# First graph layer: four chunks per TensorE turn, a ring of eight weight tiles, one buffer of destination factors

**Profile.** How to read it: one execution, slowest core, us unless ns; L and a number is a source line. 1 busy time by engine, 2 the same in 40 slices (tenths; PEclk the granted TensorE clock), 3 DMA queues, 4 the chain that set the end, 5 groups by cost and what they waited for, 6 DMA issues and landing times. The chain is left out here.

```text
span 5039.1 us, 80987 instructions
## 1 busy us (share of the span) xinstructions
PE 4772.5 (95%) x25172; PEld 2381.3 (47%) x25172; DVE 4275.7 (85%) x3135; ACT 4025.3 (80%) x6846; POOL 2888.0 (57%) x3471
## 2 busy tenths in 40 slices
PE   6699999999999999999999999399999999999998
PEld 5122222222222222222222222288888888888887
DVE  5799999999999999999999999377777777777775
ACT  3688888888888898889889888477777777777775
POOL 0789999899899899899899988100000000000001
PEclk9899999999999999999999999699999999999999
DMA  8765555556455555555555543698888888888883
GB/s 205 125 111 98 105 101 109 96 101 114 90 108 107 95 109 102 97 109 98 106 101 105 109 93 72 122 194 163 165 161 154 165 162 162 162 164 165 159 159 63
DMA packets 616538, 628.47 MB, mean 125 GB/s; under 512 B 27648, under 2 KB 603776, under 8 KB 616064
## 3 DMA queue, kind: packets, MB, share of 16 engines
q1 hardware_dynamic: 616064, 622.60, 65.6%
HBM read 605.55 MB, written 16.92 MB: 124 GB/s over the span
## 5 line engine op out<-in xcount | busy, mean ns | idle before, releaser
L783 DVE SCALAR_TENSOR_TENSOR l_W<-l_W,l_gT 128x2048 f32<-128x2048 f32 x1024 | 2286.8, 2268 | 27.9 <-ACT l_W L908 19.7
L1018 PE MATMUL l_acc<-l_W,V 128*64 128x512 f32 x8192 | 1954.1, 608 | 114.9 <-DVE l_W L783 46.5
L1313 PE MATMUL l_acc<-l_x,l_w 128*128 128x257 f32 x8192 | 1782.1, 381 | 45.0 <-DMA l_x<-x_dram 35.1
L1313 PEld LDWEIGHTS l_acc<-l_x,l_w 128*128 128x128 f32 x8192 | 1559.0, 190 | 268.1 <-issue 37.6
L835 POOL TENSOR_SCALAR l_W<-l_ab,fac_t 128x512 f32<-128x512 f32 x2048 | 1386.5, 694 | 123.2 <-PE l_den L1025 118.8
L908 ACT ACTIVATE l_W<-l_ab,fac_t 128x512 f32<-128x512 f32 x2048 | 1316.4, 710 | 160.1 <-PE l_den L1025 157.4
L1018 PEld LDWEIGHTS l_acc<-l_W,V 128*64 128x64 f32 x8192 | 522.2, 137 | 1485.6 <-issue 832.5
L841 POOL TENSOR_TENSOR adj_ring<-adj_ring,l_shown 128x1024 f32<-128x1024 f32 x512 | 1099.1, 2147 | 91.6 <-ACT adj_ring L920 91.6
L1276 ACT ACTIVATE l_w<-l_at,neg_bound,hv 128x512 f32<-128x512 f32 x1024 | 777.7, 806 | 465.5 <-PE l_acc L1313 452.3
L1214 DVE SCALAR_TENSOR_TENSOR l_w<-l_at,l_w 128x1024 f32<-128x1024 f32 x512 | 624.4, 1219 | 455.4 <-ACT l_w L1276 454.3
L1025 PE MATMUL l_den<-l_W,fac_z 128*32 128x512 f32 x8192 | 984.7, 598 | 0.0
(11 more groups left out here) (115 smaller groups left out, 1206.4 us busy)
## 6 DMA issues: line engine op xcount, KB each, us to landing
adj_ring<-in_adj_dram SPq DMA_DIRECT2D x1024, 512.0 KB, 9.0
f_first<-in_adj_dram SPq DMA_DIRECT2D x32, 512.0 KB, 7.3
l_ab<-a_dram SPq DMA_DIRECT2D x64, 256.0 KB, 6.1
f_x_in<-in_x_dram SPq DMA_DIRECT2D x64, 128.0 KB, 4.5
E<-in_x_dram SPq DMA_DIRECT2D x64, 128.0 KB, 10.7
x_dram<-l_y SPq DMA_DIRECT2D x64, 128.0 KB, 1.8
l_x<-x_dram SPq DMA_DIRECT2D x16, 512.0 KB, 16.1
l_xn<-x_dram SPq DMA_DIRECT2D x16, 512.0 KB, 11.3
```

The lines of the kernel that those rows point to most:

```text
L783: dve.scalar_tensor_tensor(out=w, in0=w, scalar=1.0, in1=g.unsqueeze(1).to_broadcast([P, H, SUP]), op0=ALU.max, op1=ALU.mult).then_inc(w_m ...
L1018: last = pe.matmul(acc[h // 2][half, :], V[:, c, h, :], W[:, c % WR, h, :], start=(c == 0), stop=(c == T - 1))
L1313: mm = pe.matmul(acc[b][it][:, 0:D + 1], w[:, g % RING, h * SUP + it * P:h * SUP + (it + 1) * P], X1[:, c, :], start=(c == 0), stop=(c == ...
```

**Timings so far.**

| | before |
|---|---|
| time, median of 3 runs (lowest to highest) | 5037.66 us (5030.51 to 5038.61) |
| profiled execution: its time, span of its profile | 5041.02 us, 5039.1 us |
| TensorE (PE) busy | 4772.5 us, 95% |
| VectorE (DVE) busy | 4275.7 us, 85% |
| ScalarE (ACT) busy | 4025.3 us, 80% |
| GpSimd (POOL) busy | 2888.0 us, 57% |
| mean granted TensorE clock | 0.98 of full speed |

**Reference program.**

```python
def _L0_gnn_ref(h, adj_bias, W, a):
    Wh = (h @ W).reshape(n, H, D)
    a_i, a_j = (a[:, :D], a[:, D:])
    e_i = jnp.einsum('nhd,hd->nh', Wh, a_i)
    e_j = jnp.einsum('nhd,hd->nh', Wh, a_j)
    e = jax.nn.leaky_relu(e_i[:, None, :] + e_j[None, :, :], NEG_SLOPE)
    mask = (adj_bias == 0.0)[:, :, None]
    e = e + adj_bias[:, :, None]
    e = jnp.where(mask, -jnp.inf, e)
    ...
    alpha = jax.nn.softmax(e, axis=1)
    out = jnp.einsum('ijh,jhd->ihd', alpha, Wh).reshape(n, H * D)
    return jax.nn.elu(out)
...
x = _layernorm(x + _L0_gnn_ref(x, adj, L0_gnn_W, L0_gnn_a), axis=-1)
x = _layernorm(x + _L1_gnn_ref(x, adj, L1_gnn_H_v), axis=-1)
```

**Change tried.** The ring has eight slots. TensorE takes four chunks at a time, numerators of all four and then denominators of all four. The destination factors have one buffer, which is loaded head by head at the end of a supertile, each head when its last reader is done. The loops of SyncE, GpSimd and ScalarE have one supertile in the body. ScalarE copies the numerators of the previous supertile before chunk 4 and the denominators before chunk 7 (before: chunks 2 and 3). The scratch for dynamic DMA goes from 1024 to 64.

```diff
-WR = 6
+WR = 8
...
-        ab = sb("ab", [P, 2, H, SUP])
+        ab = sb("ab", [P, H, SUP])
...
-        ab_loaded = [sem(f"ab_loaded{b}") for b in range(2)]
+        ab_loaded = [sem(f"ab_loaded{h}") for h in range(H)]
...
-        SUMS_AT = (T % WR if T % WR else WR) - 2
+        PC = 4
+        SUMS_AT = WR - PC
...
-            def load_ab(s, b):
-                gate(sp, at_act, (s - 1) * T, sp_passed)
-                gate(sp, at_pool, (s - 1) * T, sp_passed)
+            def load_ab(s):
                 for h in range(H):
-                    sp.dma_start(ab[:, b, h, :], sh.a_dram[h:h + 1, bass.ds(s * SUP, SUP)].to_broadcast([P, SUP])
-                                 ).then_inc(ab_loaded[b], 16)
+                    if h == H - 1:
+                        gate(sp, at_pool, s * T, sp_passed)
+                    elif h >= HA:
+                        gate(sp, ab_freed, s, sp_passed)
+                    elif h == HA - 1:
+                        gate(sp, at_act, s * T, sp_passed)
+                    else:
+                        gate(sp, ab_used, (s - 1) * (HA - 1) + h + 1, sp_passed)
+                    sp.dma_start(ab[:, h, :], sh.a_dram[h:h + 1, bass.ds(s * SUP, SUP)].to_broadcast([P, SUP])
+                                 ).then_inc(ab_loaded[h], 16)
...
-                    if c == 2 * TOP_AT + 7 and not last:
-                        load_ab(s + 1, 1 - b)
...
+                if not last:
+                    load_ab(s + 1)
...
-            def outer(s, b, c):
-                if c == 0:
-                    need(act, ab_loaded[b], (s - b) * (8 * H) + 16 * H)
+            def outer(s, c):
                 need(act, mm_done, done_before(s, c))
                 for h in range(HA):
-                    last = act.activation(W[:, c % WR, h, :], ab[:, b, h, :], ACT.Copy, scale=F.t[:, c, h:h + 1])
+                    if c == 0:
+                        need(act, ab_loaded[h], s * 16 + 16)
+                    last = act.activation(W[:, c % WR, h, :], ab[:, h, :], ACT.Copy, scale=F.t[:, c, h:h + 1])
+                    if c == T - 1 and h < HA - 1:
+                        last.then_inc(ab_used, 1)
...
-                    if c == SUMS_AT + 1 and not first:
+                    if c == SUMS_AT + PC - 1 and not first:
                         copy_denominators(s - 1)
...
-            halves(act, body)
+            body(0, True, False)
+            with act.Fori(1, NS - 1) as s:
+                body(s, False, False)
+            body(NS - 1, False, True)
...
-            def products(s, g):
-                for c in (2 * g, 2 * g + 1):
+            def products(s, n):
+                chunks = range(PC * n, PC * n + PC)
+                for c in chunks:
                     need(pe, w_made, s * T + (c + 1))
...
-                for c in (2 * g, 2 * g + 1):
+                for c in chunks:
                     if c == 0:
                         need(pe, sums_copied, s * 3)
...
-    nc = _bacc.Bacc("TRN2", target_bir_lowering=False, num_devices=1, dynamic_dma_scratch_size=1024)
+    nc = _bacc.Bacc("TRN2", target_bir_lowering=False, num_devices=1, dynamic_dma_scratch_size=64)
```

More of the change, by code:

```diff
@@ L670, in fast_layer0 @@
         top_made, top_stored, tops_loaded, grown_made = sem("top_made"), sem("top_stored"), sem("tops_loaded"), sem("grown_made")
-        ab_loaded = [sem(f"ab_loaded{b}") for b in range(2)]
-        sums_copied, pool_passed = sem("sums_copied"), sem("pool_passed")
+        ab_loaded = [sem(f"ab_loaded{h}") for h in range(H)]
+        ab_used, ab_freed, sums_copied, pool_passed = sem("ab_used"), sem("ab_freed"), sem("sums_copied"), sem("pool_passed")
         nums_done = sem("nums_done")
@@ L698, in when @@
             return (c - start) // STEP if c >= start and (c - start) % STEP == 0 and (c - start) // STEP < IT else None
[L700 to L708, removed]
         @block.sync
@@ L735, in store_x1, with body @@
                 sp.dma_start(sh.x1_dram[bass.ds(s * SUP + it * P, P), :], y[:, it % 2, :]).then_inc(x1_stored[it % 2], 16)
-            def body(s, b, first, last):
+            def body(s, first, last):
                 for c in range(T):
@@ L752, in body @@
                             load_window(sp, R, adj, 0, w, R.loaded1)
+                if not last:
+                    load_ab(s + 1)
             for i in range(2):
                 sp.sem_inc(x1_stored[i], 16)
-            load_ab(0, 0)
+            load_ab(0)
             load_window(sp, R, adj, 0, 1, R.loaded0)
             load_window(sp, R, adj, 0, 2, R.loaded0)
-            halves(sp, body)
+            body(0, True, False)
+            with sp.Fori(1, NS - 1) as s:
+                body(s, False, False)
+            body(NS - 1, False, True)
             for it in range(IT):
@@ L829, in _ @@
         def _(pool):
-            def outer(s, b, c):
-                if c == 0:
-                    gate(pool, ab_loaded[b], (s - b) * (8 * H) + 16 * H, pool_passed)
+            def outer(s, c):
                 gate(pool, mm_done, done_before(s, c), pool_passed)
                 for h in range(HA, H):
-                    last = pool.tensor_scalar(W[:, c % WR, h, :], ab[:, b, h, :], F.t[:, c, h:h + 1], 0.0, ALU.mult, ALU.add)
+                    if c == 0:
+                        gate(pool, ab_loaded[h], s * 16 + 16, pool_passed)
+                    last = pool.tensor_scalar(W[:, c % WR, h, :], ab[:, h, :], F.t[:, c, h:h + 1], 0.0, ALU.mult, ALU.add)
+                    if c == T - 1 and h < H - 1:
+                        last.then_inc(ab_freed, 1)
                 last.then_inc(at_pool, 1)
@@ L874, in score_parts, with body @@
                 pool.tensor_tensor(out=ex[:, b, :], in0=y[:, b, :], in1=sh.hv[:, :], op=ALU.mult).then_inc(parts_made, 1)
-            def body(s, b, first, last):
+            def body(s, first, last):
                 for c in range(T):
-                    outer(s, b, c)
+                    outer(s, c)
                     g = c // 2 + AHEAD - 1
@@ L891, in _ @@
                 mask(0, g)
-            halves(pool, body)
+            body(0, True, False)
+            with pool.Fori(1, NS - 1) as s:
+                body(s, False, False)
+            body(NS - 1, False, True)
             for it in range(IT + 1):
@@ L1038, in body @@
             def body(s, first, last):
-                for g in range(PAIRS):
-                    for c in (2 * g, 2 * g + 1):
+                for n in range(T // PC):
+                    for c in range(PC * n, PC * n + PC):
                         if when(c, BACK_AT) is not None and not first:
                             turn_back(s - 1, when(c, BACK_AT))
-                    products(s, g)
+                    products(s, n)
             pe.sem_inc(back_made, 1)
```

**After the run.** Run time went up by 0.87%.

| | before | after |
|---|---|---|
| time, median (lowest to highest) | 5038.14 us (5030.51 to 5041.95) | 5081.08 us (5075.30 to 5086.11) |
| ratio to before, 95% interval | | 1.0087 [1.0069, 1.0104] |
| span of the profile | 5039.1 us | 5079.4 us |
| PE, DVE, ACT, POOL busy, us | 4772.5, 4275.7, 4025.3, 2888.0 | 4710.3, 4280.1, 4021.1, 2888.0 |
| mean granted TensorE clock | 0.98 | 0.974 |

What follows compares the result with a forecast made beforehand. The prediction took VectorE to bound the first layer. From 5037.7 us it took 19.7 us of waits for ScalarE, added 5 us for boundaries and 2 us for a longer last block: 5025 us, range 5012 to 5060 us.

Steps and rivals of the forecast that it cites:

- VectorE bounds the first layer: First layer: a pair of chunks costs VectorE 5.80 us, TensorE 5.44 us, so fewer numerator-denominator changes alone give nothing.
- the deeper ring: Supertile boundaries: eight slots let weights be made about 5.7 us earlier, removing 19.7 us of VectorE's waits for ScalarE.
- VectorE's stall of 3.92 us: At 902 us in the trace, VectorE stood 3.92 us after ScalarE branched back and stood for 8.78 us.
- The allowance of 0.4 us for each of 13 boundaries: Supertile boundaries in the first layer: 0.4 us lost at each of 13 where ScalarE branches back, 5 us in all.
- The estimate that the load of the single buffer mostly hides behind the same pause: Supertile boundaries: the factors, loaded only after the last chunk's weights, mostly hide behind ScalarE's pause after its branch back.
- the strongest way to the other side: Reload plus pause outlast the ring: VectorE loses 3.9 us at 13 boundaries, 51 us, total 5069; slower by over 0.2%: 0.23.

**Why the prediction was wrong.**

The prediction was 5025 us, 13 us faster; the kernel took 5081.1 us, 43 us slower. The main cause: the change gave ScalarE's loop one supertile in place of two, so that it branches back 13 times and not 5, and ScalarE stands for 7 to 10 us behind each branch (118.9 us over the 13). With this loop alone put back the changed kernel took 5054.2 us in place of 5081.1, which is 27 of the 43 us lost. The second cause is the single buffer of destination factors, whose load the program can't start before the last weights of a supertile are made. It costs 14 to 20 us, by two kernels that leave the reloads out (every supertile computes with the factors of the first, so that only their time counts). The two account for the whole:

| time in us | factors loaded for each supertile | loaded once |
|---|---|---|
| loops of one supertile | 5081.1 (the change) | 5067.0 |
| loops of ScalarE, GpSimd and SyncE of two | 5056.0 | 5036.3 (before: 5037.3) |

Point by point:

- The step that VectorE bounds the first layer, so that fewer changes between numerators and denominators give nothing by themselves, was right. TensorE's busy time fell by 62 us and nothing came of it; with two chunks at a time again the changed kernel took 5083.5 us, the same.
- The failed step on which the others rest: the deeper ring was to let the weights at the boundary be made 5.7 us earlier, more than VectorE's stall of 3.92 us, so that its 19.7 us of waits for ScalarE would vanish. With the ring of eight, all loops as before and no reloads, VectorE still lost 16.5 us at the same five branches, up to 3.5 us each. The slot was not what ScalarE waited for longest. In the kernel before, GpSimd wrote into the same slots 6.2 us earlier than ScalarE (904.69 against 910.88), and in the 20 us ahead of the branch ScalarE was busy for 19.54 us in both kernels. ScalarE ended its last pair of weights 3.4 us before VectorE began on that pair (899.29 against 902.66 us), and a lead of that size does not cover a pause of 8.8 us.

```profile
896.74 2.55 ACT L908 ACTIVATE l_W<-l_ab,fac_t 128x512 f32<-128x512 f32 x4
...
902.66 4.46 DVE L783 SCALAR_TENSOR_TENSOR l_W<-l_W,l_gT 128x2048 f32<-128x2048 f32 x2
```

- The allowance of 0.4 us for each of 13 boundaries, 5 us in all, was ten times too small. VectorE's waits for late weights and late sums came to 57.9 us, of which 4.3 us stood at each of the 13 boundaries. Their count was right and their price was taken as if the ring hid them.
- The estimate that the load of the single buffer mostly hides behind the same pause failed in part. Behind ScalarE's pause it did hide: ScalarE waited 2.2 us in all for it. GpSimd waited 100 us in all; taking the load away gave 14 us with loops of one supertile and 19.7 us with loops of two. How much of this is GpSimd's wait and how much the longer pauses of TensorE that come with the load (last section) was not separated.
- The prediction named as the strongest way to the other side that reload and pause outlast the ring, with 3.9 us lost at each of 13 boundaries and 5069 us in all. That is what happened, at 4.3 us in place of 3.9.
- A lag of TensorE, which the prediction did not count, is part of the chain and not its root. ScalarE copies the sums in its own order, so its pause delays the copy, and TensorE waited 104 us for it. With the copies moved forward this wait was gone, the time 5074.5 us (a gain not clear of the measurement): 73.5 us of TensorE's own pauses, up to 6.8 us each, came out from under it.

The Trainium skill's page "Runtime: NRT & Kernel Launch", section "Instruction fetch mechanics", says that each engine prefetches its instructions in order and that a taken branch to a target outside the small window it holds must first fetch it from memory. The trace agrees as far as it can show: the pauses stand right behind the branches, all 26 of the changed kernel carry the label "issue", and their number goes with the number of branches. Part 3 of the pages counts the packets of the instruction queue q14 (packets, MB, share), here before, after, and with ScalarE's loop alone put back:

```profile
q14 instruction: 231, 1.89, 0.2%
```

```profile
q14 instruction: 260, 2.12, 0.2%
```

```profile
q14 instruction: 231, 1.89, 0.1%
```

**What to carry to other kernels.**

Before making a loop body smaller, look at what each engine does right after its branch back, and multiply that pause by the new number of branches; a full engine such as ScalarE here, with a lead of 3.4 us over the engine that consumes its work, passes much of it on (of 8.8 us VectorE felt 3.9). When a stall is to be cured by a deeper ring, first see in the trace whether it is a slot that the producer waits for to the end: a second producer that writes the same slots earlier says that it is not. A buffer that is given up for room turns a hidden load into one that can start only at the boundary, where everything else is late too.

**What the runs showed of the hardware.**

The pause after a branch differs by engine and by loop. ScalarE: 8.8 us before the change and 8.3 us with loops of two and no reloads; in the changed kernel two pauses, 6.55 and 3.00 us, with two chunks of work between them. The split comes with the reloads: with loops of one supertile and the factors loaded once, ScalarE stood in one piece, 8.0 to 8.4 us, at all 13 branches. GpSimd: up to 7.9 us in a loop of one supertile and nothing to be seen in a loop of two, where ScalarE still stood 8.3 us. VectorE, whose loop has always had one supertile and the fewest instructions (96 multiplications and transpositions in each), never stood more than 0.3 us with "issue" in the first layer of the kernels before and after.

TensorE's loop has one supertile in all kernels. Its pause did not come from the blocks of four. At boundaries where ScalarE does not branch, it stood 3.2 us in the kernel before; with blocks of four and the loops of ScalarE, GpSimd and SyncE of two supertiles, it stood 6.46 us with the reloads and 1.04 us without them:

```profile
1110.12 2.83 PE L1038 MATMUL l_acc<-l_W,V 128*64 128x512 f32 x6 [6.46 <-DVE l_W L786]
```

```profile
1101.68 2.78 PE L1036 MATMUL l_acc<-l_W,V 128*64 128x512 f32 x11 [1.04 <-DVE l_W L784]
```

Why GpSimd's pause came and went, and how the reloads act on the pauses of ScalarE and TensorE, stays open.

One wait can also hide another's name: ScalarE's pause behind a branch is labelled "issue" in the changed kernel (6.55 us) and put down to TensorE in the kernel before (8.78 us), where GpSimd, which needed the same release, had written 6.2 us earlier.
